# Dense experts: VectorE multiplies the next chunk's first expert before it adds a chunk's results

**Trace summary.** One profiled execution on the slowest core, in us unless ns is written; L12 is line 12 of the kernel. 1 busy time (PEld: TensorE's weight loads), 2 busy tenths in 40 slices (PEclk: granted clock), 3 DMA queues, 4 the chain that ended last, 5 costly groups with the idle time before them and its releaser, 6 DMA issues. The chain is left out here.

```text
span 4304.3 us, 67569 instructions
## 1 busy us (share of the span) xinstructions
PE 3752.1 (87%) x20000; PEld 2801.4 (65%) x20000; DVE 2586.4 (60%) x4489; ACT 1667.6 (39%) x2699; POOL 1157.5 (27%) x1044
## 2 busy tenths in 40 slices
PE   4999886899999999999999999993999987993471
PEld 3888642466666666666666666652999986992471
DVE  4788565867676776767767776444344445443364
ACT  2777542043444433434344344443333333320350
POOL 0000000043333333434334343440222221003215
PEclk8999887599999999999999999995999998995695
DMA  3333159110101001010010100002211112533464
GB/s 105 113 125 119 58 175 280 29 31 5 42 6 41 5 6 42 6 41 6 4 44 4 43 4 6 1 0 65 66 56 61 54 49 101 188 127 115 146 206 114
DMA packets 168610, 289.47 MB, mean 67 GB/s; under 512 B 47747, under 2 KB 144373, under 8 KB 159490
## 3 DMA queue, kind: packets, MB, share of 16 engines
q1 hardware_dynamic: 156348, 253.58, 19.1%
q0 software_dynamic: 12112, 34.08, 2.5%
HBM read 214.88 MB, written 72.97 MB: 67 GB/s over the span
## 5 line engine op out<-in xcount | busy, mean ns | idle before, releaser
L1334 ACT ACTIVATE at_P<-at_S 128x512 f32<-128x512 f32 x1352 | 808.9, 598 | 922.0 <-PE at_S L1381 804.8
L1207 DVE TENSOR_REDUCE at_part<-at_T 128x512 f32 (+1 forms) x1092 | 745.3, 690 | 407.8 <-PE at_T L1358 406.2
L1192 POOL TENSOR_TENSOR at_even<-at_even,at_P 128x512 f32<-128x512 f32 x568 | 735.2, 1294 | 808.2 <-ACT at_P L1334 802.1
L1396 PE MATMUL at_UR<-at_P,at_V 128*64 128x512 f32 x2496 | 598.9, 596 | 0.0
L1381 PE MATMUL at_S<-at_Qhi,at_Khi 98*128 (+1 forms) x1248 | 523.9, 420 | 1.4 <-ACT at_P L1334 1.4
L1381 PE MATMUL at_S<-at_Qlo,at_Khi 98*128 (+1 forms) x1248 | 488.9, 392 | 0.0
L1381 PE MATMUL at_S<-at_Qhi,at_Klo 98*128 (+1 forms) x1248 | 488.0, 391 | 0.0
L1358 PE MATMUL at_T<-at_Khi,at_Qhi 98*128 (+1 forms) x1092 | 425.3, 400 | 0.0
L1220 DVE TENSOR_TENSOR at_odd<-at_odd,at_P 128x512 f32<-128x512 f32 x560 | 403.8, 721 | 27.2 <-ACT at_P L1334 7.2
L1396 PEld LDWEIGHTS at_UR<-at_P,at_V 128*64 128x64 f32 x2496 | 182.6, 137 | 357.4 <-issue 331.8
L1381 PEld LDWEIGHTS at_S<-at_Qhi,at_Khi 98*128 98x128 f32 x1248 | 234.5, 188 | 124.8 <-issue 87.2
(11 more groups left out here) (310 smaller groups left out, 7062.1 us busy)
## 6 DMA issues: line engine op xcount, KB each, us to landing
ga_adj<-in_adj_dram SPq DMA_DIRECT2D x26, 1664.0 KB, 7.0
ca_adj<-in_adjT_dram SPq DMA_DIRECT2D x26, 1664.0 KB
ed_rows<-combine SPq DMA_DIRECT2D x52, 512.0 KB, 3.7
es_w<-in_L_ffn_W_dram SPq DMA_DIRECT2D x64, 256.0 KB
qc<-lu_hilo SPq DMA_DIRECT2D x32, 416.0 KB, 4.6
kc<-lu_hilo SPq DMA_DIRECT2D x32, 416.0 KB, 4.4
slots_in<-rt_zero POOLq DMA_DIRECT2D x11, 768.0 KB, 14.0
es_x<-slots_in SPq DMA_DIRECT2D x32, 264.0 KB
```

The lines of the kernel that those rows point to most:

```text
L1192: pool.tensor_tensor(even[:, :], even[:, :], Pr[slot_p(kind, j)][:, :], ALU.add).then_inc(even_sum, 1)
L1207: dve.tensor_reduce(part[:, at, n:n + 1].rearrange("p a t -> p (a t)"), Tp[slot][:, :], AX.X, ALU.max).then_inc(top_part, 1)
L1334: act.activation(Pr[slot_p(kind, j)][:, :], Sp[slot_s(kind, j)][:, :], ACT.Exp, scale=SCALE).then_inc(expd, 1)
L1396: done = pe.matmul(Up[half * UP:(half + 1) * UP, :], V[b][:, j, :], Pr[slot_p(kind, j)][:, :], start=(j < 2), stop=(j >= T - 2))
```

**Timings so far.**

| what | before |
|---|---|
| median of 3 runs (lowest to highest) | 4306.13 us (4297.44 to 4307.08) |
| the profiled execution: its time, its span | 4305.97 us, 4304.3 us |
| TensorE busy over the whole span (matmuls) | 3752.1 us, 87% |
| VectorE busy over the whole span | 2586.4 us, 60% |
| the dense stage, 3013 to 3545 us: TensorE, VectorE, ScalarE, GpSimd busy | 500.69, 219.54, 185.90, 153.47 us |
| mean granted TensorE clock in that stage | 0.96 |

**Computes.**

```python
shared = _swiglu(x2, sh_wg, sh_wu, sh_wd)
g = jnp.einsum('th,ehi->tei', x2, r_wg)
u = jnp.einsum('th,ehi->tei', x2, r_wu)
y = jnp.einsum('tei,eih->teh', jax.nn.silu(g) * u, r_wd)
routed = jnp.einsum('teh,te->th', y, combine)
return (shared + routed).reshape(b, s, h) + residual
```

**Change tried.** VectorE's loop is cut into three functions. The first chunk is written out ahead of the loop, and the loop runs over chunks 1 to 12. In a chunk, the sums of the chunk before come between expert 0's `ed_a` and its `ed_alo`, and the statistics of the chunk before come behind expert 2's `ed_alo`. The last chunk's sums and statistics follow the loop. The other engines' programs are as they were.

```diff
-            with dve.Fori(0, NCQ) as c:
+
+            def sums(c):
+                dve.wait_ge(y_done, c * ALL + (ALL + 2))
+                dve.wait_ge(back_added, c + 2)
+                for q in range(2):
+                    at = bass.ds(c * 2 + q, 1)
+                    done = dve.tensor_tensor(H[:, at, :], H[:, at, :], y[q], ALU.add)
+                done.then_inc(added, 1)
+
+            def statistics(c):
+                dve.wait_ge(added, c + 2)
+                for q in range(2):
+                    at = bass.ds(c * 2 + q, 1)
+                    dve.bn_stats(core.stats[:, at, :], H[:, at, :]).then_inc(counted, 1)
+
+            def chunk(c, first):
                 for e in range(ALL):
...
                     dve.tensor_tensor(a[slot(e)][:, :], source[:, :], gu[slot(e)][:, 1, :], ALU.mult).then_inc(acted, 1)
+                    if e == 0 and not first:
+                        sums(c - 1)
                     dve.wait_ge(hi_done, g + 1)
                     dve.tensor_tensor(alo[slot(e)][:, :], a[slot(e)][:, :], ahi[slot(e)][:, :].bitcast(F32), ALU.subtract).then_inc(lo_done, 1)
+                    if e == 2 and not first:
+                        statistics(c - 1)
                     if e == 8:
...
-                dve.wait_ge(y_done, c * ALL + (ALL + 2))
-                dve.wait_ge(back_added, c + 2)
-                for q in range(2):
-                    at = bass.ds(c * 2 + q, 1)
-                    done = dve.tensor_tensor(H[:, at, :], H[:, at, :], y[q], ALU.add)
-                done.then_inc(added, 1)
-                dve.wait_ge(added, c + 2)
-                for q in range(2):
-                    at = bass.ds(c * 2 + q, 1)
-                    dve.bn_stats(core.stats[:, at, :], H[:, at, :]).then_inc(counted, 1)
+
+            chunk(0, True)
+            with dve.Fori(1, NCQ) as c:
+                chunk(c, False)
+            sums(NCQ - 1)
+            statistics(NCQ - 1)
             dve.wait_ge(counted, T)
```

**Predicted.** TensorE was taken to bound the dense stage. 12 boundaries x (3.7 - 0.15) = 43 us, less 2 us or so for the longer VectorE program, gave 41 us won: 4265 us predicted, between 4255 and 4281.

**After the run.** Run time went down by 1.0%.

| what | before | after |
|---|---|---|
| median (lowest to highest) | 4303.18 us (4297.44 to 4307.08, 4 runs) | 4258.02 us (4254.91 to 4262.29, 4 runs) |
| ratio to before, 95% interval | | 0.9897 [0.988, 0.9914] |
| profiled execution: its time, its span | 4305.97 us, 4304.3 us | 4254.91 us, 4253.3 us |
| dense stage, from the first gate matmul to the last sums | 3013.17 to 3544.41: 531.2 us | 3011.15 to 3498.33: 487.2 us |
| mean pitch of the chunks, from first to last sums | (3544.41 - 3058.86) / 12 = 40.46 us | (3498.33 - 3056.83) / 12 = 36.79 us |

The kernel became 45.2 us faster. The dense stage gives 44.1 us of it in the two profiled executions. Their spans lie 51 us apart; the other 7 us are in stages whose program the change left alone: 2 us ahead of the dense stage and 5 us behind it.

The account below looks back on a forecast made before the run.

Parts of the forecast that it names:

- the floor is 36.7 us: Dense stage, inside a chunk: 306 back-to-back TensorE matmuls at about 0.12 us each need about 36.7 us.
- A boundary costs 3.7 us: Between chunks of the dense stage: 3.7 us lost, 2.32 us TensorE idle and about 1.4 us slow clock behind it.
- A stall of 0.1 to 0.2 us: After the change, at each chunk's first down product: TensorE still waits 0.1 to 0.2 us for expert 0's low part.
- the longer VectorE program: VectorE's program as a whole: its greater length takes 2 us or so off the 43 us won at 12 boundaries.
- the small stall still brings the slow clock: Chunk boundaries, lesser case: the remaining stall still slows the clock, so only about 12 x 2.1 = 25 us are won.
- Sums and statistics inside the first three experts: Chunk start, no-gain case: they starve TensorE by as much as the old gap; time stays near 4306 us.

**Why the prediction was right, and where it was off.**

**The main cause.** The kernel after is 45.2 us faster (4303.18 to 4258.02 us) because TensorE no longer waits for VectorE at the 12 chunk boundaries. Before, TensorE stood idle for 2.32 us at each: VectorE waited for the last down product, added, took statistics, and only then made the next chunk's first `ed_a`, which frees the gate tile. Behind the gap the clock was granted at 0.57 to 0.68 over 4 us, at 11 of the 12 boundaries. Both are gone: the mean pitch of the chunks, from one chunk's sums to the next one's, fell from 40.46 to 36.79 us. Two runs show it. With the new form of the loop but the old order the kernel took 4305.38 us against 4302.74 us before, which is no difference. With the old order and 18 useless matmuls in each gap it took 4284.74 us; there the next gate products start as late as before, behind the same `ed_a`, so what is won is the clock alone. By the pitches, 27.7 us of the dense stage's 44.1 us are the idle time and 16.3 us the clock.

**TensorE bounds the chunk, and the floor is 36.7 us.** The forecast took 306 matmuls at about 0.12 us. Held: between two boundaries after the change a chunk takes 37.0 us (sums at 3093.84 and 3130.84 us), the floor and a stall. The 0.12 us was reached with some luck: it was read from a stretch with 249 matmuls in 29.50 us, which makes 0.118 us, since the count takes in matmuls that reach over the stretch's edges. Rounded, it is the spacing from start to start; unrounded, it would have put the floor at 36.3 us and the gain near 47 us.

**A boundary costs 3.7 us, of which 2.32 us are idle time and about 1.4 us the clock.** The mechanism and the size of the clock's part held: by the run with the filled gap it is 1.36 us. The idle time was mis-sized. The profile counts 2.32 us from the modelled end of the last matmul, but from start to start 2.60 us pass where 0.12 us would do, and the second matmul behind the gap comes 0.1 us late, so the wait costs about 2.6 us, and a mean boundary 4.0 us. That the forecast had 3.7 us owed something to luck. It compared the matmuls of a full chunk with a mean over 12 intervals, and the last of these is shorter: the last chunk has no gate products of a next chunk to run, 24 matmuls or 2.9 us less, which takes 0.24 us off the mean. Between ordinary boundaries the old pitch was 40.8 us with the slow clock (matmuls restart at 3061.09 and 3101.88 us) and 39.3 us at the one boundary without it (3346.54 to 3385.82 us), so one slow stretch costs 1.5 us, and 11 of 12 boundaries had one.

**A stall of 0.1 to 0.2 us stays at the first down product.** The trace has 0.19 us of waiting, and the next matmul follows after 0.22 us instead of 0.12 us. An ordinary chunk of 37.0 us against the floor of 36.72 us makes 0.28 us in all: the forecast's 0.15 us was too low.

**Less 2 us or so for the longer VectorE program.** This term had no row behind it and is not seen at that size: with the new loop form alone the kernel's time was 1.0004 [0.9993, 1.0015] of the time before. Its stage was 2.2 us longer (533.5 against 531.2 us), but that is explained by all 12 of its boundaries having the slow clock (1.5 us) and gaps of 2.37 instead of 2.32 us (0.6 us), and only the latter can be the program's. The misses together: 2 us for this term and 12 x 0.24 = 2.9 us for the boundary were forecast too little, and 12 x 0.13 = 1.6 us for the stall that stays too much. That leads from 41 us to about 44 us, which the dense stage won; the kernel became 45.2 us faster.

**If the small stall still brings the slow clock, only 25 us are won.** It did not: over 478 us of the stage the granted clock is 1.00, where it was 0.96 before. Gaps of 0.92 and 1.48 us did not bring it either, in 12 boundaries each.

**Sums and statistics inside the first three experts could starve TensorE.** They do not. VectorE starts the fourth expert's `ed_a` right behind the statistics (3098.82 us), 1.4 us ahead of the gate products that need its tile (3100.19 us). The statistics' place does matter: directly behind the sums they make the first down product wait 0.92 us, the pitch is 37.68 us, and the kernel takes 4275.13 us.

**The two halves do not add up.** Expert 0's product ahead of the sums, alone, won 33.1 us in the dense stage; the statistics behind expert 2, alone, 26.7 us; both together 44.1 us, not 59.8 us. Either half shortens the gap enough (to 0.92 or 1.48 us) that the slow clock is gone, so each alone collects the same 16 us.

**What stays open.** The profiled executions of the two halves, and that with the filled gap, reach the dense stage 3 to 7 us later than that of the kernel before (3017.3, 3020.2 and 3015.7 against 3013.2 us), in stages whose program was not changed. The full change's reaches it 2 us earlier, and so does that of the new loop form with the old order (3011.5 us). Most of this lies in the attention ahead of it: from the first to the last start of one of its matmuls (`at_S` from `at_Qhi` and `at_Khi`) 2013.3 us pass before, 2012.0 us after the full change, 2017.3, 2019.0 and 2016.9 us in the three late ones. Behind the dense stage 753 to 760 us pass. The runs of the kernel before spread over 15 us themselves. The cause stays open, and differences of 5 us between whole kernels are not explained here.

A granted clock between 0.5 and 1 is a mean over its stretch. At the boundary of the kernel before where TensorE resumed at 3224.21 us, matmuls start 0.12 us apart at first and then 0.21 us apart:

```profile
3225.14 0.28 PE L1720 MATMUL ed_gu<-mo_Xhi,mo_wulo 128*128 x1
...
3225.26 0.35 PE L1720 MATMUL ed_gu<-mo_Xlo,mo_wuhi 128*128 x1
...
3225.41 0.42 PE L1720 MATMUL ed_gu<-mo_Xhi,mo_wuhi 128*128 x1
...
3225.62 0.42 PE L1720 MATMUL ed_gu<-mo_Xhi,mo_wulo 128*128 x1
```

The granted clock (third number from the end) is 1.00 in the first stretch and 0.50 in the second, so full speed (2.4 GHz) and half (1.2 GHz) share the 4 us:

```profile
3224.21:3225.20 0.99, 0.99 (x8) 0.99 (x9) 0.43 (x1) 0.58 (x2) 0.33 (x1) 1.00 0.00 0
3225.50:3228.50 3.00, 3.00 (x16) 3.00 (x16) 1.27 (x3) 1.11 (x3) 0.83 (x2) 0.50 0.00 0
```

The Trainium skill, in "TensorE: Matmul & The Clock Gate", Part 1, says that this gate was seen at half and at full alone in three measured kernels, and that values between them were inferred from durations. These rows agree. The Trainium skill's "Perfetto Trace Analysis", under Matmul Optimizations, asks for matmuls back to back in batches, because the engine's power follows its use; the run with the filled gap puts a price on that here, 1.36 us for each gap of 2.3 us.

**What to carry to other kernels.**

Look at the boundary of an outer loop for an engine that finishes the old pass before it makes the one small product that lets TensorE go on: moving that product ahead of the finishing work, and the work that nobody waits for (here the statistics) behind the next products that are waited for, took the stall at the boundary from 2.48 to 0.19 us (start to start, beyond the ordinary 0.12 us). Price a gap of TensorE as idle time and the slow clock behind it. Here the second part was gone as a whole once the gap was 1.48 us or less; two measures that each shorten the gap then share it and do not add. Read a stall from start to start of the matmuls: here the profile's idle time came out 0.16 us shorter. Compare a floor with the pitch between ordinary boundaries, not with a mean that has a shorter last pass in it.

**What the runs showed of the hardware.**

- The slow clock did not come at once when TensorE resumed, and the delay drifted. In the kernel before it was 0.5 us at the first boundary and grew to 1.6 us at the seventh; the eighth had no slow clock, and the ninth to the eleventh had it after 0.3 to 0.4 us. With the new loop form and the old order it lay between 0.2 and 1.5 us.
- Gaps of 2.32 us brought the slow clock at 11 of 12 boundaries of the kernel before, those of 2.37 us at 12 of 12; gaps of 1.48, 0.92 and up to 0.20 us, the last with the spare matmuls in place, at none of 12 each. The length is not the whole of it: the one boundary with a 2.32 us gap and a full clock (at 3346.54 us) followed a row of boundaries like it. With the drift above, it seems to matter also when the gap falls, which no run tested; where between 1.48 and 2.32 us the slow clock begins is not shown either.
- Eighteen matmuls that compute nothing of use made the kernel 18 us faster (4284.74 against 4302.74 us).
